# Plain products of a tile of ones in place of identity transposes as TensorE's idle work

**Profile.** How to read it: one execution, slowest core, us unless ns; L and a number is a source line. 1 busy time by engine, 2 the same in 40 slices (tenths; PEclk the granted TensorE clock), 3 DMA queues, 4 the chain that set the end, 5 groups by cost and what they waited for, 6 DMA issues and landing times.

```text
span 135.9 us, 3412 instructions; the slowest of 8 cores (133.8 to 135.9 us)
## 1 busy us (share of the span) xinstructions
PE 128.1 (94%) x1130; PEld 117.0 (86%) x1130; DVE 120.1 (88%) x415; ACT 89.1 (66%) x250; POOL 68.4 (50%) x144
## 2 busy tenths in 40 slices
PE   5999999789999999999999999999999999999970
PEld 5998998689889986698869959969999999999850
DVE  1669999997979999899999989958999999979892
ACT  3115597967299987999999999915734271297400
POOL 2346428898699713259225581292616860271040
PEclk9999999959999999999999999999999999999996
DMA  3699882247600000000000000000000001101104
GB/s 110 142 346 307 191 241 60 46 106 123 115 5 0 0 7 0 0 0 5 0 5 5 0 5 0 0 0 0 5 0 0 5 0 41 39 0 43 39 0 154
DMA packets 7672, 7.29 MB, mean 54 GB/s; under 512 B 740, under 2 KB 7528, under 8 KB 7656
## 3 DMA queue, kind: packets, MB, share of 16 engines
q1 hardware_dynamic: 7512, 6.95, 19.5%
q10 hardware_dynamic: 144, 0.13, 0.3%
HBM read 6.03 MB, written 1.05 MB: 52 GB/s over the span
## 4 chain that ended last, share of the span: by engine, by line
PE 84%; DVE 9%; ACT 3%; issue 1%; POOL 0%; DVEq 0%; POOLq 0%
PE work L939 49%; PE work L925 15%; PE work L1044 6%; PE work L1059 6%; PE work L966 4%; PE work L1067 1%; DVE xt_hl L732 1%; PE work L956 1%; DVE stats L711 1%; ACT xt_hl L512 1%; PE work L1032 1%; DVE spare L912 1%; DVE x_odd L639 1%; DVE left_hl L903 1%; DVE w_k L661 1%
## 5 line engine op out<-in xcount | busy, mean ns | idle before, releaser
L543 ACT ACTIVATE heads<-heads,s_neg 128x256 f32<-128x256 f32 x64 | 32.0, 524 | 0.4 <-POOL s_neg L423 0.4
L806 DVE CUSTOM_DVE_ANT_0 heads<-work,adj_n 128x256 f32<-128x256 f32 x64 | 23.0, 417 | 1.3 <-PE work L1044 1.3
L939 PE MATMUL work<-w_h,xt_hl 128*128 128x256 f32 (+1 forms) x144 | 19.1, 283 | 0.0
L925 PE MATMUL work<-ident,heads 128*128 128x128 f32 x128 | 18.3, 276 | 0.0
L939 PEld LDWEIGHTS work<-w_h,xt_hl 128*128 128x128 f32 x144 | 17.8, 189 | 0.1
L939 PE MATMUL work<-w_v,xt_hl 128*128 128x256 f32 (+2 forms) x108 | 17.1, 305 | 0.0
L925 PEld LDWEIGHTS work<-ident,heads 128*128 128x128 f32 x128 | 14.2, 140 | 2.6 <-issue 2.2
L939 PEld LDWEIGHTS work<-w_v,xt_hl 128*128 128x128 f32 x108 | 15.0, 189 | 0.3 <-issue 0.2
L423 POOL TENSOR_SCALAR s_neg<-s_top 128x2 f32<-128x2 f32 x32 | 6.6, 216 | 15.3 <-DVE s_top L806 15.2
L939 PE MATMUL work<-left_hl,adj_hl 128*128 128x258 f32 (+1 forms) x96 | 13.7, 287 | 0.4 <-ACT left_hl L591 0.3
L543 ACT ACTIVATION_READ_ACCUMULATOR heads<-heads,s_neg 128x1 f32 x64 | 13.9, 217 | 0.0
(11 more groups left out here) (143 smaller groups left out, 304.0 us busy)
## 6 DMA issues: line engine op xcount, KB each, us to landing
adj_n<-in_adj SPq DMA_DIRECT2D x4, 256.0 KB, 7.0
heads<-in_L_gnn_Wk SPq DMA_DIRECT2D x4, 256.0 KB, 9.6
out_x<-x_even SPq DMA_DIRECT2D x8, 128.0 KB, 1.7
x_even<-in_x SPq DMA_DIRECT2D x3, 256.0 KB, 6.6
edge_rows<-in_L_gnn_bk SPq DMA_DIRECT2D x3, 128.0 KB, 8.7
heads<-in_L_gnn_W_v SPq DMA_DIRECT2D x2, 128.0 KB, 5.6
heads<-in_L_gnn_Wq SPq DMA_DIRECT2D x1, 256.0 KB, 6.8
heads<-in_L_gnn_Wv SPq DMA_DIRECT2D x1, 256.0 KB, 8.5
```

The source lines that it names most:

```text
L543: last = nc.scalar.activation(row_slot(g, h)[:, at], row_slot(g, h)[:, at], ACT.Exp, bias=s_neg[:, g, h, r:r + 1], accum_out=s_sum[:, g, r ...
L806: last = nc.vector.tensor_tensor_reduce(row_slot(g, h)[:, r * N:(r + 1) * N], scores_ps(g, h)[:, r * N:(r + 1) * N], adj_n[:, g, r, :], SC ...
L925: last = nc.tensor.transpose(dst[:, k * 256 + r * P:k * 256 + (r + 1) * P], src(r, k), ident[:, :])
L939: last = nc.tensor.matmul(dst[:, r], lhs(p, k, r), rhs(q, k, r), start=begins, stop=ends)
```

**Old kernel.**

| | before |
|---|---|
| median of 3 runs | 137.37 us (137.35 to 139.74) |
| profiled execution's own time | 137.7 us |
| its span, slowest core (core 2) | 135.9 us |
| spans of the 8 cores | 133.8 to 135.9 us |
| mean granted TensorE clock, cores 0 to 7 | 1.000, 0.979, 0.979, 0.992, 0.980, 0.994, 0.995, 0.996 |
| busy, core 2 | PE 128.1, DVE 120.1, ACT 89.1, POOL 68.4 us |
| chain that ended last | PE 84%, DVE 9%, ACT 3% |

**Task.**

```python
h = relu(layernorm(x)); x = x + softmax(rowsum((q @ k.T) * adj)) * (h @ Wv.T)        # layer 0
h = relu(layernorm(x)); x = x + attention_8_heads(h, scores * (adj + adj)) @ Wo.T + bo  # layer 1
h = relu(layernorm(x)); x = x + (adj @ (h @ W + b)) / rowsum(adj)                    # layer 2
h = relu(layernorm(x)); x = x + relu(sum_k (transition^k @ h) @ Wk[k] + bk[k])       # layer 3
```

**Change tried.** Two tiles of 128 x 128 are added. VectorE fills one with 1.0 and copies it to the other as fp32r, ahead of all else that it does. An idle product is then a plain matmul of this tile with itself, instead of a transpose of the identity. TensorE waits for VectorE's copy before the first group and for the identity only after it. The first group has 22 products instead of 20; the groups of 5, 2 and 2 keep their numbers and places.

```diff
-IDLE = (20, 5, 2, 2)
+IDLE = (22, 5, 2, 2)
...
+        warm_in = sb("warm_in", [P, P])
+        warm = sb("warm", [P, P], F32R)
...
+            nc.vector.memset(warm_in[:, :], 1.0).then_inc(s_warm, 1)
+            dve.wait_ge(s_warm, 1)
+            nc.vector.tensor_copy(warm[:, :], warm_in[:, :]).then_inc(s_warm, 1)
             nc.vector.memset(ones[:, :, :, :], 1.0).then_inc(s_ones, 1)
...
             def idle(times):
                 for _ in range(times):
-                    nc.tensor.transpose(work[:, quiet, 0:P], ident[:, :], ident[:, :])
-
-            pe.wait_ge(s_ident, 3)
+                    nc.tensor.matmul(work[:, quiet, 0:P], warm[:, :], warm[:, :], start=True, stop=True)
+
+            pe.wait_ge(s_warm, 2)
             taken = 0
             for _, step, g, h in PLAN:
                 if step in ON_TENSOR:
                     if taken < len(IDLE):
                         idle(IDLE[taken])
+                    if taken == 0:
+                        pe.wait_ge(s_ident, 3)
                     taken += 1
```

More of the change, by code:

```diff
@@ L248, in graph_layers_kernel @@
         s_bias_in, s_bv_in, s_rows_in, s_edge_in = sem("s_bias_in"), sem("s_bv_in"), sem("s_rows_in"), sem("s_edge_in")
-        s_ident, s_ones, s_made, s_pool_made = sem("s_ident"), sem("s_ones"), sem("s_made"), sem("s_pool_made")
+        s_ident, s_warm, s_ones, s_made, s_pool_made = sem("s_ident"), sem("s_warm"), sem("s_ones"), sem("s_made"), sem("s_pool_made")
         s_stored = sem("s_stored")
```

**Outcome.** New time over old: 1.0217, so slower.

| | before | after |
|---|---|---|
| median | 137.62 us (137.35 to 139.74, 4 runs) | 140.32 us (140.13 to 140.48, 4 runs) |
| ratio, 95% interval | | 1.0217, 1.0174 to 1.026 |
| span, slowest core | 135.9 us | 138.7 us |
| spans of the 8 cores | 133.8 to 135.9 us | 136.6 to 138.7 us |
| start of the first idle product | 1.56 us | 1.30 us |

The kernel became slower: 140.32 us is 2.7 us above the median of the four runs of before, and about 2.9 us above the 137.37 us of its three lower ones. In the comparison three runs of before took 137.35 to 137.86 us; the one of 139.74 us fell into the chip's slower state and is left out of the ratio. The interval, 1.7 to 2.6%, shows a loss; it leaves open whether the loss is over 2%.

What follows compares the result with a forecast made beforehand. The change was taken to act only in the first 6 us, where TensorE waits for x; later clock falls separate the cores. 0.2 us less of 137.37 gave 137.2 us, 8 times in 10 between 136.0 and 138.1.

Steps and rivals of the forecast that it cites:

- Where the idle group begins: Start of TensorE's first idle products: near 1.05 instead of 1.56 us, with VectorE's memset and cast put first.
- The pace of the products at the slow clock: First idle group: 0.23 us per product, so 22 take 5.0 us and end at 6.05 us, as before.
- That the clock comes up as before or sooner: Behind the first idle group: clock perhaps half a microsecond sooner, gaining the products there 0.2 to 0.5 us.
- That little of a change in the first microseconds reaches the end: From the first 6 us to the end: little of the early gain arrives, 0.2 us less of 137.37.
- That some core still meets the later fall: Behind a stretch with gaps, clock halves, twelve products taking 2.91 against 1.69 us; some core should still meet it.
- That its absence would be worth 1.4 us: If the later halving of the clock went from every core, about 1.4 us more would go, to 135.9.
- The strongest way to a slower time: Idle products keep the clock down longer, or slowest core meets a second fall, about 1.2 us: 138.5 us.

**Why the prediction was wrong.**

The measured cause is the kind of idle product: plain fp32r products 128 columns wide don't bring TensorE's clock up, and the fp32 transposes did. The kernel after ran at the slow pace (1.2 GHz) until 12.9 to 16.2 us, depending on the core, and the kernel before until 4.6 to 7.5 us. When the idle products were made 256 columns wide and nothing else was changed, the kernel took 137.62 us instead of 140.32, a ratio to the kernel before of 0.9995 (0.9947 to 1.0044). The forecast was 137.2 us, 8 times in 10 between 136.0 and 138.1. Its steps:

- **Where the idle group begins.** Forecast was 1.05 us. It was 1.30: VectorE's fill took 0.17 us and its cast 0.23, where small tiles had shown 0.07 and 0.17. The error is harmless; with wide products begun at 1.30 us no time was gained over 1.56.
- **The pace of the products at the slow clock.** Forecast was 0.23 us each, 22 in 5.0 us, and an end of the group near 6.05 us. Measured: 22 in 4.96 us, and an end at 6.26 us. Right, but for the later start. This agreement is what made the trap: same pace, same busy share, other effect. (For the quick pace the forecast took 1.58 us for twelve as 0.12 us each; it is 0.13. Nothing hangs on it.)
- **That the clock comes up as before or sooner.** This is the step that failed. The prediction took any back-to-back stream of matmuls as equal for the clock: the idle products "only keep it busy". The runs tell them apart. With transposes of the ones the clock was up by 7.5 us and the kernel took 137.57 us. With plain fp32r products of the identity it stayed slow to 13 us and more and the kernel took 140.63 us. So it was neither the ones nor the start.
- **That little of a change in the first microseconds reaches the end.** It holds for a gain and not for a loss. It was read from two cores of the kernel before that reached the same products at 25.64 and 25.63 us though their clocks had come up at 4.6 and 7.5 us. VectorE had the tile that the first transposes need ready at nearly the same time on both (5.86 and 5.93 us). The core with the early clock was through with its idle products before that and stood idle for 0.59 us, and again for 0.30 us at its first real products (the lines below); the other core had neither wait. The sooner clock was lost in those waits, and the run with 256 columns, whose clock was up by 6.4 us, gained nothing either. In the kernel after TensorE had no such wait: it was on the path from 1.3 to 14.65 us without a gap, and the 2.9 us lost by 14 us are found in the spans (138.7 against 135.9 us).

```profile
6.01 0.63 PE L925 MATMUL work<-ident,spare 128*128 128x128 f32 x4 [0.59 <-DVE spare L721]
...
8.80 0.66 PE L939 MATMUL work<-w_v,xt_hl 128*128 128x128 f32 x4 [0.30 <-DVE xt_hl L732]
```

- **That some core still meets the later fall**, a drop of the granted clock to a half behind a stretch with gaps. Right: two cores of the profiled run after had it, at 1.2 GHz from about 31 to 34.5 us. It is in both kernels and is not the difference. That its absence would be worth 1.4 us was somewhat high (and 137.2 less 1.4 is 135.8, not the 135.9 given): the kernel before, run again, took 136.08 to 136.78 us in the four runs in which no core had it, 0.8 to 1.5 us below its median of 137.6.
- **The strongest way to a slower time** named the right mechanism, "idle ones keep the clock down longer", but priced it at 138.5 us, and the chance of a loss over 2% at 0.04. Its price could be bounded from the trace of before: three groups of real products (twelve of 128 columns, eight and four of 256) took 1.58, 1.18 and 0.73 us at the full clock there, so half the pace could cost them up to 3.5 us. In the kernel after they took 2.79, 2.02 and 1.13 us, 2.45 us more, and the two idle groups of two between them 0.37 us more (0.63 and 0.52 against 0.40 and 0.38). Together that is 2.8 us.

The Trainium skill, "TensorE: Matmul & The Clock Gate", Part 4 (PE-mode transpose), says that in transpose mode the full clock doesn't engage, since it doesn't count as busy in the same way. This case shows the contrary for fp32 transposes: they raised the clock by 7.5 us at the latest, and the plain fp32r products didn't. By that sentence the change should have been a gain. Part 1 of the same page says that it is not the number of matmuls that counts but sustained time. Here 4.96 us of narrow fp32r matmuls without a gap didn't raise the clock, nor did the twelve real ones behind them; the measurement decides.

**What stays open.** The plain products that raised the clock were 256-column fp32r ones, narrow bf16 ones at about twice the rate of starts, and narrow fp32 ones, which appear as two matmuls each. The fp32 transposes appear as one matmul each, with the width and the pace of the fp32r products that failed, and raise the clock too. What these four share is not shown. The transposes differ from the failing products in type as well as in kind, and an fp32r transpose was not run; so it is not settled whether transposing as such matters, and the plain fp32 products show only that it isn't needed.

**What to carry to other kernels.**

A matmul that only keeps the clock up has to be of a kind that is seen to do so: look at the pace of the real matmuls behind it, not at PE's busy share or at the granted clock ahead of its first logged change. Here narrow fp32r products were worth nothing (139.69 us in one run without any, 140.32 with 31 of them), and doubling their width cost hardly any time and gave all back. When a change touches what happens before the clock is up, price the whole stretch up to the next possible rise at the slow pace before calling the start slack. Waits for data can swallow a gain there; they don't swallow a loss as large as this one.

**What the runs showed of the hardware that was not expected.**

- At the slow clock the width of the fp32r products did not set their pace: 22 with 128 columns took 4.96 us and 22 with 256 columns 5.04 us on a core where the clock rose only at their end. That the weight load set it is argued, not shown.
- With no idle product at all the clock rose at 12 to 14.9 us; with 31 narrow fp32r ones at 12.9 to 16.2 us. The real work ahead of the rise was much the same: four transposes, twelve fp32r products of 128 columns, then up to twelve of 256, and on most cores up to eight transposes, on the last ones the first products of 65 columns too.
- The later fall of the clock comes near 28 us in the kernels whose clock is up by 7.5 us, at 29 to 30.3 us without idle products and at 31 us in the kernel after, each time in or behind the same stretch with gaps (0.7 us each on most cores, up to 1.2 us on some) before the 65-column products and before the transposes of `w_col`. It met none to three of the eight cores in each profiled run, and it decides between 136.1 to 136.8 us and 137.3 us or more for the kernel before.
